# Rotations and squares through PSUM, transposes between score pairs, a fused last unit, and weighings in another order

### What does this kernel compute?

```python
q1, q2 = (_rope(q1, cos, sin), _rope(q2, cos, sin))
k1, k2 = (_rope(k1, cos, sin), _rope(k2, cos, sin))
s1 = jnp.einsum('bhtd,bhsd->bhts', q1, k1) * scale + mask
s2 = jnp.einsum('bhtd,bhsd->bhts', q2, k2) * scale + mask
a1 = jax.nn.softmax(s1, axis=-1)
a2 = jax.nn.softmax(s2, axis=-1)
diff = a1 - lam * a2
out = jnp.einsum('bhts,bhsd->bhtd', diff, v)
mean = jnp.mean(out, axis=(1, 3), keepdims=True)
var = jnp.var(out, axis=(1, 3), keepdims=True)
out = (out - mean) * jax.lax.rsqrt(var + EPS)
...
return out @ Wo
...
y = jnp.fft.irfft(kv_f * kernel_f, n=fft_size)[..., :L]
out = y + kv * D[None, None, None, :, None]
out = jnp.einsum('bijhl,bhil->bjhl', out, q_)
```

### What was edited?

Each rotation now multiplies its first half in place in PSUM, for all ten items. The square of the group norm is formed in PSUM. The factors are the reciprocals, of which the second of each pair is then multiplied by minus lambda. PE transposes unit k-3 between the two pairs of score products of unit k, no longer behind them. Half of the last unit's differences come from DVE in fused operations, where ACT scaled them. The weighings run through sequence 0 first, and PE, ACT and DVE have new orders behind the units. The diff is cut to its core.

```diff
-    IN_PLACE = 5
-    rot = m.sb("p0_rot", [P, 2, 2, T])
+    rot = m.sb("p0_rot", [P, 2, T])
...
-        if i < IN_PLACE:
-            nc.vector.tensor_tensor(ps[:, 0:T], ps[:, 0:T], trig[:, 0, :], ALU.mult).then_inc(roped, 1)
-            nc.vector.tensor_tensor(rot[:, i % 2, 1, :], ps[:, T:2 * T], trig[:, 1, :], ALU.mult).then_inc(roped, 1)
-        else:
-            nc.vector.tensor_tensor(rot[:, i % 2, :, :], ps[:, 0:2 * T].rearrange("p (a t) -> p a t", a=2), trig, ALU.mult)\
-                .then_inc(roped, 2)
+        nc.vector.tensor_tensor(ps[:, 0:T], ps[:, 0:T], trig[:, 0, :], ALU.mult).then_inc(roped, 1)
+        nc.vector.tensor_tensor(rot[:, i % 2, :], ps[:, T:2 * T], trig[:, 1, :], ALU.mult).then_inc(roped, 1)
 
     def add(dve, i):
         b, n = divmod(i, NW)
         dve.wait_ge(roped, 2 * i + 2)
-        plain = proj_ps[i % 2][:, 0:T] if i < IN_PLACE else rot[:, i % 2, 0, :]
         out = K[:, b, :] if n == 0 else Q[:, b, n - 1, :]
-        nc.vector.tensor_tensor(out, plain, rot[:, i % 2, 1, :], ALU.add).then_inc(added, 1)
+        nc.vector.tensor_tensor(out, proj_ps[i % 2][:, 0:T], rot[:, i % 2, :], ALU.add).then_inc(added, 1)
...
-            if i - 2 < IN_PLACE:
-                pe.wait_ge(added, i - 1)
-            else:
-                pe.wait_ge(roped, 2 * (i - 1))
+            pe.wait_ge(added, i - 1)
...
-    def act_scale_last(act):
-
-        u = N - 1
-        act.wait_ge(factor_done, 2 * u + 4)
-        act.wait_ge(diff_done, u - 1)
-        for r in range(R // 2, R):
-            last = nc.scalar.activation(scaled[:, u % 2, r, :], probs[:, u % 3, r, :], ACT.Copy,
-                                        scale=factor[:, u % 2, r:r + 1])
-        last.then_inc(last_scaled, 1)
-
...
+    def dve_factors(dve, u, first, end):
+
+        rows = slice(2 * first, 2 * end)
+        nc.vector.reciprocal(factor[:, u % 2, rows], sums[:, u % 2, rows]).then_inc(factor_done, 1)
+
+    def dve_signed(dve, u, first, end, n):
+
+        dve.wait_ge(factor_done, n)
+        late = factor[:, u % 2, :].rearrange("p (k h) -> p k h", h=2)[:, first:end, 1]
+        nc.vector.tensor_scalar(late, late, minus_lam[:, :], None, ALU.mult).then_inc(factor_done, 1)
+
     def dve_last_factors(dve, half):
 
-        u, rows = N - 1, slice(half * R // 2, (half + 1) * R // 2)
-        dve.wait_ge(exped, R * u + R // 2 * (half + 1))
-        nc.vector.reciprocal(recip[:, u % 2, rows], sums[:, u % 2, rows]).then_inc(factor_done, 1)
-        dve.wait_ge(factor_done, 2 * u + 2 * half + 1)
+        u, first, end = N - 1, half * KV0 // 2, (half + 1) * KV0 // 2
+        dve.wait_ge(exped, R * u + 2 * end)
         if half == 0:
             dve.wait_ge(scaled_done, u - 1)
-        nc.vector.tensor_tensor(factor[:, u % 2, rows], recip[:, u % 2, rows],
-                                sign[:, :, :].rearrange("p k h -> p (k h)")[:, rows], ALU.mult).then_inc(factor_done, 1)
+        dve_factors(dve, u, first, end)
+        dve_signed(dve, u, first, end, 2 * u + 2 * half + 1)
+
+    def dve_diff(dve, u, kvs, done):
+        pair = scaled[:, u % 2, 2 * kvs.start:2 * kvs.stop, :].rearrange("p (k h) t -> p k h t", h=2)
+        nc.vector.tensor_tensor(diff[:, u % 2, kvs, :], pair[:, :, 0, :], pair[:, :, 1, :], ALU.add).then_inc(done, 1)
+
+    def dve_last_diffs(dve):
+
+        u, kvs = N - 1, range(KV0 // 2, KV0)
+        plain = bank[3][:, 0:KV0 // 2 * T].rearrange("p (k t) -> p k t", k=KV0 // 2)
+        dve.wait_ge(factor_done, 2 * u + 4)
+        dve.wait_ge(turned, u - 1)
+        for at, kv in enumerate(kvs):
+            nc.vector.tensor_scalar(plain[:, at, :], probs[:, u % 3, 2 * kv, :], factor[:, u % 2, 2 * kv:2 * kv + 1], None,
+                                    ALU.mult).then_inc(last_plain, 1)
+        for at, kv in enumerate(kvs):
+            dve.wait_ge(last_plain, at + 1)
+            nc.vector.scalar_tensor_tensor(diff[:, u % 2, kv, :], probs[:, u % 3, 2 * kv + 1, :],
+                                           factor[:, u % 2, 2 * kv + 1:2 * kv + 2], plain[:, at, :], ALU.mult, ALU.add)\
+                .then_inc(last_diff, 1)
+
+    def dve_difference(dve, u):
+        dve.wait_ge(scaled_done, u + 1)
+        if u == N - 1:
+            dve_diff(dve, u, slice(0, KV0 // 2), diff_done)
+            return
+        if u >= 2:
+            dve.wait_ge(turned, u - 1)
+        dve_diff(dve, u, slice(0, KV0), diff_done)
...
-            nc.vector.reciprocal(recip[:, u % 2, :], sums[:, u % 2, :]).then_inc(factor_done, 1)
+            if u >= 2:
+                dve.wait_ge(scaled_done, u - 1)
+            dve_factors(dve, u, 0, KV0)
         if k < N - 1:
             dve_turn(dve, k - 4)
         if inside(k - 1) and k < N:
             u = k - 1
-            dve.wait_ge(factor_done, 2 * u + 1)
             if u == 0:
                 dve.wait_ge(p0["lam"], 6)
-                dve.wait_ge(env["ones_set"], 2)
-            if u >= 2:
-                dve.wait_ge(scaled_done, u - 1)
-            nc.vector.tensor_tensor(factor[:, u % 2, :], recip[:, u % 2, :],
-                                    sign[:, :, :].rearrange("p k h -> p (k h)"), ALU.mult).then_inc(factor_done, 1)
-        if inside(k - 2):
-            u = k - 2
-            dve.wait_ge(scaled_done, u + 1)
-            if u == N - 1:
-                dve.wait_ge(last_scaled, 1)
-            if u >= 2:
-                dve.wait_ge(turned, u - 1)
-            pair = scaled[:, u % 2, :, :].rearrange("p (k h) t -> p k h t", h=2)
-            nc.vector.tensor_tensor(diff[:, u % 2, :, :], pair[:, :, 0, :], pair[:, :, 1, :], ALU.add)\
-                .then_inc(diff_done, 1)
+            dve_signed(dve, u, 0, KV0, 2 * u + 1)
+        if inside(k - 2) and k < N:
+            dve_difference(dve, k - 2)
...
 
+            if at == 2:
+                pe_turn(pe, k - 3)
...
-    def pe(pe, k):
-        if inside(k - 3):
-            u = k - 3
+    def pe_turn(pe, u):
+        if inside(u):
             if u == 0:
                 pe.wait_ge(env["ident_in"], 16)
             if u >= 2:
                 pe.wait_ge(dT_done, u - 1)
             pe.wait_ge(diff_done, u + 1)
+            if u == N - 1:
+                pe.wait_ge(last_diff, KV0 // 2)
             for kv in range(KV0):
                 last = nc.tensor.transpose(dT_ps[u % 2][:, kv * T:(kv + 1) * T], diff[:, u % 2, kv, :], ident[:, :])
             last.then_inc(turned, 1)
...
+        square = square_ps[b]
         dve.wait_ge(moments_done, b + 1)
-        nc.vector.tensor_tensor(square[:, b, :], mean, mean, ALU.mult).then_inc(power_done, 1)
-        dve.wait_ge(power_done, 2 * b + 1)
-        nc.vector.tensor_tensor(power, power, square[:, b, :], ALU.add).then_inc(power_done, 1)
+        nc.vector.tensor_copy(square, mean).then_inc(power_done, 1)
+        dve.wait_ge(power_done, 3 * b + 1)
+        nc.vector.tensor_tensor(square, square, mean, ALU.mult).then_inc(power_done, 1)
+        dve.wait_ge(power_done, 3 * b + 2)
...
-    PARTS = [(0, 0, 0), (0, 1, 0), (1, 0, 0), (1, 1, 0), (0, 0, 1), (0, 1, 1), (1, 0, 1), (1, 1, 1)]
+    PARTS = [(0, 0, 0), (0, 0, 1), (0, 1, 0), (0, 1, 1), (1, 0, 0), (1, 0, 1), (1, 1, 0), (1, 1, 1)]
...
-            h0["act_scale_last"](act)
-            for u in range(4, 8):
-                h0["act_turn"](act, u)
+            h0["act_turn"](act, 4)
+            h0["act_turn"](act, 5)
+            cv["act_store"](act, 1)
+            h0["act_turn"](act, 6)
+            h0["act_turn"](act, 7)
+            cv["act_store"](act, 2)
+            cv["act_store"](act, 3)
+            mo["w_high"](act, 0)
             o0["act_normalise"](act, 0)
-            cv["act_store"](act, 1)
-            cv["act_store"](act, 2)
-            mo["w_high"](act, 0)
-            cv["act_store"](act, 3)
             cv["act_store"](act, 4)
+            cv["act_store"](act, 5)
             o0["act_normalise"](act, 1)
-            cv["act_store"](act, 5)
-            mo["w_high"](act, 1)
             cv["act_store"](act, 6)
             cv["act_store"](act, 7)
+            mo["w_high"](act, 1)
...
-            nc.vector.memset(env["sign"][:, :, 0:1], 1.0).then_inc(env["ones_set"], 1)
             pr["dve_first"](dve)
-            for k in range(h0["units"] + 2):
-                if k == 7:
-                    h0["dve_turn"](dve, 3)
+            for k in range(h0["units"]):
                 h0["dve_max"](dve, k)
                 for i in pr["items"].get(k, []):
                     pr["rotate"](dve, i)
                     pr["add"](dve, i)
                 if k == 6:
                     pr["dve_values"](dve)
-                if k == 8:
-                    h0["dve_last_factors"](dve, 1)
+                if k == 7:
+                    h0["dve_turn"](dve, 3)
                 h0["dve"](dve, k)
-                if k == 7:
-                    o0["dve_stats"](dve, 0)
-                    h0["dve_last_factors"](dve, 0)
-                    o0["dve_moments"](dve, 0)
-                if k == 8:
```

(85 more changed lines are left out.)

### What does the profiler show before the change?

One profiled execution on the slowest core, in us unless ns is written; L12 is line 12 of the kernel. 1 busy time (PEld: TensorE's weight loads), 2 busy tenths in 40 slices (PEclk: granted clock), 3 DMA queues, 4 the chain that ended last, 5 costly groups with the idle time before them and its releaser, 6 DMA issues.

```text
span 200.3 us, 4166 instructions; the slowest of 8 cores (197.7 to 200.3 us)
## 1 busy us (share of the span) xinstructions
PE 184.4 (92%) x1362; PEld 164.8 (82%) x1362; DVE 156.2 (78%) x398; ACT 113.1 (56%) x392; POOL 110.5 (55%) x123
## 2 busy tenths in 40 slices
PE   7999999689989799999999979999999999989890
PEld 7756755476979799999988979999999998878780
DVE  0477999944577376998668899999999977778864
ACT  2279879785852344443423966887788666117020
POOL 3336889720765259549705277677767783025222
PEclk9999999966999999999999999999999999999998
DMA  6975899991000189999505666898800000000001
GB/s 162 230 222 135 186 295 355 326 349 45 0 5 0 20 231 322 340 323 282 173 0 160 171 248 230 255 306 259 268 2 3 2 0 5 0 0 3 0 0 52
DMA packets 18133, 29.87 MB, mean 149 GB/s; under 512 B 2720, under 2 KB 7104, under 8 KB 18112
## 3 DMA queue, kind: packets, MB, share of 16 engines
q1 hardware_dynamic: 18112, 29.60, 48.5%
HBM read 29.31 MB, written 0.29 MB: 148 GB/s over the span
## 4 chain that ended last, share of the span: by engine, by line
PE 72%; DVE 15%; POOL 5%; issue 4%; ACT 2%; POOLq 0%; DVEq 0%
PE scores L104 21%; PE scores L93 6%; PE bank L1441 6%; PE bank L1032 5%; PE scores L1958 4%; PE bank L342 4%; PE scores L512 3%; POOL ln_rstd L188 3%; PE bank L1431 3%; PE scores L1412 3%; DVE a_negmax L434 2%; PE scores L1032 2%; DVE ln_stats L140 2%; DVE X L160 2%; PE bank L1421 2%
## 5 line engine op out<-in xcount | busy, mean ns | idle before, releaser
L1206 POOL TENSOR_TENSOR a_w_lo<-a_w_full,a_w_hi 128x512 fp32r<-128x512 f32 x16 | 21.2, 1327 | 6.8 <-ACT a_w_hi L1196 6.8
L427 ACT ACTIVATE a_probs<-scores,a_negmax 128x128 f32<-128x128 f32 x64 | 22.5, 384 | 3.7 <-DVE a_negmax L434 3.7
L875 POOL TENSOR_TENSOR m_w_lo<-m_w_raw,m_w_hi 128x1024 fp32r<-128x1024 f32 x8 | 19.0, 2378 | 6.7 <-ACT m_w_hi L867 5.7
L407 POOL TENSOR_TENSOR a_scaled<-a_probs,a_factor 128x1024 f32<-128x1024 f32 (+1 forms) x8 | 16.6, 2076 | 7.1 <-DVE a_factor L476 6.8
L1278 POOL TENSOR_TENSOR a_normed<-a_probs,a_recip 128x256 f32<-128x256 f32 x16 | 11.4, 709 | 16.4 <-DVE a_recip L1339 16.3
L188 POOL TENSOR_TENSOR ln_rstd<-ln_var_eps,minus_half 128x1 f32<-128x1 f32 x12 | 6.5, 550 | 25.1 <-DVE ln_var_eps L148 25.1
L1299 ACT ACTIVATE a_probs<-scores,a_negmax 128x128 f32<-128x128 f32 x32 | 11.5, 363 | 14.1 <-DVE a_negmax L1328 14.1
L916 ACT ACTIVATE m_act_g<-scores 128x256 f32<-128x256 f32 x16 | 6.1, 383 | 18.4 <-PE scores L104 15.4
L1958 PE MATMUL scores<-ones 128*128 128x128 f32 x106 | 14.8, 294 | 1.1 <-DVE sign L2105 1.1
L1958 PEld LDWEIGHTS scores<-ones 128*128 128x128 f32 x106 | 14.1, 210 | 1.2 <-DVE sign L2105 1.1
L1214 POOL TENSOR_TENSOR a_wv_lo<-a_wv_full,a_wv_hi 128x256 fp32r<-128x256 f32 x16 | 14.4, 899 | 0.0
(11 more groups left out here) (258 smaller groups left out, 602.8 us busy)
## 6 DMA issues: line engine op xcount, KB each, us to landing
a_w_raw<-in_a_w SPq DMA_DIRECT2D x10, 512.0 KB, 5.3
m_w_raw<-in_m_w SPq DMA_DIRECT2D x8, 512.0 KB, 15.1
a_w_more<-in_a_w SPq DMA_DIRECT2D x6, 512.0 KB, 6.0
a_o_raw<-in_a_wo SPq DMA_DIRECT2D x10, 256.0 KB, 4.0
c_toep<-c_rows_dram SPq DMA_DIRECT2D x1, 2048.0 KB, 13.2
m_w_down<-in_m_down SPq DMA_DIRECT2D x8, 256.0 KB, 14.0
a_wv_raw<-in_a_wv SPq DMA_DIRECT2D x4, 512.0 KB, 7.4
a_wv_more<-in_a_wv SPq DMA_DIRECT2D x4, 512.0 KB, 7.5
```

The source lines that it names most:

```text
L407: nc.gpsimd.tensor_tensor(scaled[:, u % 2, 0:n, :], probs[:, u % 3, 0:n, :], factor[:, u % 2, 0:n].unsqueeze(2).broadcast_to([P, n, T]), A ...
L427: nc.scalar.activation(probs[:, k % 3, r, :], s_all[k % 2][:, r * T:(r + 1) * T], ACT.Exp, bias=negmax[:, k % 2, r:r + 1], accum_out=sums[ ...
L875: nc.gpsimd.tensor_tensor(w_lo[:, e % RING, :, :], w_raw[:, e, :, :], w_hi[:, e % RING, :, :].bitcast(F32), ALU.subtract).then_inc(wlo_don ...
L1206: nc.gpsimd.tensor_tensor(w_lo[:, h % RING, :, :], w_full[:, h % 2, :, :], w_hi[:, h % RING, :, :].bitcast(F32), ALU.subtract).then_inc(wl ...
```

### What were the times without the change?

| what | before |
|---|---|
| time, median of 3 | 203.24 us (201.72 to 224.19) |
| profiled execution, its time | 202.08 us |
| its span (slowest core) | 200.3 us |
| span of the 8 cores | 197.7 to 200.3 us |
| PE busy | 184.4 us, 92% |
| DVE busy | 156.2 us, 78% |
| ACT busy | 113.1 us, 56% |
| POOL busy | 110.5 us, 55% |
| granted PE clock, tenths, 40 slices | 9999999966999999999999999999999999999998 |

### Faster or slower?

The edit cost 5.4% of the run time.

The changed kernel took 215.47 us (median of 6 runs, 213.57 to 237.37), the kernel before 202.81 us in the same comparison. The ratio is 1.0545 with a 95% interval of 1.0501 to 1.0589: slower by 5.5%, about 11 us. In three of the six executions of the changed kernel (217.20, 217.93 and 237.37 us) and in the one of 224.19 us of the kernel before a die ran slower, and the ratio leaves these out; the other three of the changed kernel took 213.57 to 213.75 us.

What follows compares the result with a forecast made beforehand. The prediction took PE and DVE as both nearly full in the steps over the units, on a path running into PE-bound experts. Its terms, +5 - 3.2, gave about +2 us: 205.2 us, range 201.0 to 208.8 us.

Steps and rivals of the forecast that it cites:

- The new wait: Steps over the units: DVE waits for four transposes and half the scores, some 1.2 us in each of five, 6 us more.
- The clock in the steps: Steps over the units: four transposes priced at about 0.5 us, half the scores at 0.75 us, with no clock fall forecast.
- The copy of unit 3: Steps over the units: moving this copy behind the maxima takes another 0.5 us off.
- The gain of the clock behind the units: Behind the units: convolution products before the transposes hold PE's clock, about 1.7 us less on output product and transposes.
- The fused last unit and the shorter way to the norms: Behind the units: these two together should give 1 us, an estimate.
- The weighings: Behind the units: weighings in order of sequence, whose sums then overlap, give 0.5 us, an estimate.
- The rotations: Steps over the units: PSUM adds about 0.15 us in five items but ends stretching beside POOL, net 0.6 us less.
- The sum: Whole kernel: +5 us by the end of the last unit's exponentials, -3.2 us behind the units, about +2 us.

### Why was the prediction wrong?

I forecast 205.2 us, with a range of 201.0 to 208.8 us, and the most weight on no change. The median was 215.47 us, and the ratio says slower by 5.5%.

**The main cause.** PE now transposes the difference of unit k-3 between the two score pairs of unit k. DVE makes that difference as its last work before the maxima of unit k, which need the second pair. So each step runs in series: difference, four transposes, half of the scores, maxima. DVE idles 1.4 to 1.5 us in front of the maxima at full clock, and 2.5 us at half clock; the profile page counts 11.6 us of idle time there against 2.7 us before. With the transposes alone put back, the kernel took 205.37 us, 1.65% above the kernel before and not 5.45%. With the transposes alone moved in the kernel before, it took 210.24 us, 4.2% above. With the transposes left between the pairs, but of a unit whose difference was one step old, it took 206.07 us, 1.8% above.

**The new wait.** I forecast 1.2 us in each of five steps, 6 us. The mechanism was right, and so nearly was its size at full clock: with only this move made, a core that kept its clock needed 5.3 us more for these steps.

**The clock in the steps.** This step of the prediction failed. It priced all of PE's work in the steps at the full clock, though the wait makes PE idle: 0.9, 0.9 and 1.4 us in steps 3 to 5 on the slowest core, where the trace before had it busy nearly all the time. In the changed kernel all eight cores fell to the lower of the two levels (0.50 of full speed, 1.2 of 2.4 GHz) for a part of the time from 26 to 50 us. With filler products on PE in these waits the level stayed at 1.00 on all cores. With only the transposes moved, the steps took 3.3 us more on a core that fell to half clock than on one that kept the full clock. The Trainium skill, in "TensorE: Matmul & The Clock Gate", Part 1: The HAM clock gate, says that "the default state is throttled, and activity releases the throttle", and the trace agrees: the level fell after steps with these waits, and stretches in which it neither rises nor falls read 0.50 or 1.00.

**The copy of unit 3, 0.5 us less.** I forecast that the steps would lose the time of this copy of transposed differences, as DVE makes it behind the last maxima. They didn't: with only the rotations changed the steps took 17.4 us, and with the whole change but the transposes 17.3 us, as the last maxima then waited 0.42 us for the scores. Instead PE waited for the copy before the first value products, 1.42 us with the transposes put back and 2.04 us in the changed kernel, where it hadn't waited before. In the changed kernel these products took 1.94 us on all cores, at half clock, against 1.07 us before.

**The gain of the clock behind the units, 1.7 us.** I forecast that PE, with convolution products laid before the transposes, would make the output product and the transposes of the last units at full clock. On the slowest core of the changed kernel they did run at full clock (1.99 and 1.04 us), but there was little to win. The product of 2.94 us and the transposes of 1.91 us that I had read in the kernel before were those of its slowest core, core 6, whose mean clock was 0.979; the other seven had 0.994 to 0.997, and on core 3 the product took 1.99 us. The span of core 6 was only 0.6 us above the next (200.3 against 199.7 us), so no more than about that could be won.

**The fused last unit and the shorter way to the norms, 1 us.** The sign was wrong. From the last maxima to the first residual it took 16.45 us on the median core against 12.5 us, and 15.8 us in a run whose clock was held full by filler products on PE, so 3.3 us of it is order. In that run the last difference was ready 7.8 us after the last maxima, against 7.6 us before, so the fused operations won nothing. The averages of sequence 0 came 3.2 us later (9.2 against 6.0 us after the last maxima), because DVE now takes the moments of sequence 0 behind the factors and differences of the last units. Besides, the scale and shift of sequence 0 now stand behind the statistics of sequence 1, and the residual of sequence 0 behind the variance of sequence 1, so sequence 0 waits for the values and averages of sequence 1. The second residual then follows 1.3 us sooner, which leaves 2 us. With the transposes back and the output product of sequence 0 put earlier besides, the kernel took 206.47 us, 1.2% above the kernel before, where 1.65% was measured with the transposes back alone, and the two can't be told apart: on cores at full clock the product came 1.3 us sooner, but the residual, which still waited for the averages of sequence 1, only 0.2 us. How much each of the orders costs in time stays open, as they weren't put back one by one.

**The weighings, 0.5 us less.** I forecast this from weighing sequence 0 first. Right: the convolution's first residual came 0.55 us sooner. But their sums now end sooner too, the filler products behind them run sooner, and PE then waits 1.83 us for the second norm, where it waited 1.19 us before. On five of the eight cores the experts began at the lower clock, and on a sixth it fell right behind their first products: over all cores their first down products came 9.1 us after the first products (median) against 8.1 us before, so the 0.5 us was lost again. In the four experiments with the new orders behind the units this clock loss showed on 3 to 8 of the eight cores; in the kernel before and the two experiments with its orders, on none. No run put the weighings back alone.

**The rotations, 0.6 us less.** Right, by the timelines: the steps took 17.4 us against 17.9 us with the rotations alone changed. By time it can't be seen, with a ratio of 1.0005 (0.9952 to 1.0058).

**The sum.** Forecast were +5 in the steps and -3.2 behind them. On the median core it was +7.0 in the steps, +2.3 from there to the convolution's residuals (4.0 - 1.3 - 0.6 + 0.2) and +1.4 up to the experts' down products, 10.7 us. So the steps brought most of the loss, but the forecast missed them by only 2.0 us; by 6.9 us it missed what lies behind the units, where it counted on 3.2 us less and 3.7 us more were measured.

### What carries over to other kernels?

When work is moved on one engine in a loop of several engines, ask how old its input is there: put ahead of what another engine waits for, work whose input was made one step ago cost nothing here, and work whose input had just been made put the engines in series. Price a new wait of TensorE twice, once for the wait and once with its work at half clock, since the slowest core sets the time and may be the one that lost its clock. When an order is changed, follow each input of the first result that the next stage needs: here the moments of sequence 0 slipped behind the last unit, and its averages came 3.2 us later. And before counting on the clock to be recovered, look at every core: the page shows the slowest one, and its loss may be its own.

### What did the runs show of the hardware?

One op of the change kept its contention. The last factors were a product of two tensors in SBUF, of which the first took 0.86 us in the kernel before, while POOL multiplied, and the second 0.16 us. The change made it an operation with one tensor, 128x2 elements, and a scalar per partition. The timeline of DVE in the changed kernel has it twice:

```profile
49.55 0.23 DVE L439 TENSOR_SCALAR a_factor<-a_factor,minus_lam 128x2 f32<-128x2 f32 x1
...
49.89 1.03 DVE L439 TENSOR_SCALAR a_factor<-a_factor,minus_lam 128x2 f32<-128x2 f32 x1
```

The timeline of POOL there:

```profile
46.86 2.27 POOL L397 TENSOR_TENSOR a_scaled<-a_probs,a_factor 128x1024 f32<-128x1024 f32 x1 [2.98 <-DVE a_factor L439]
49.86 1.04 POOL L397 TENSOR_TENSOR a_scaled<-a_probs,a_factor 128x512 f32<-128x512 f32 x1 [0.73 <-DVE a_factor L433]
```

The same operation takes 0.23 us with POOL idle and 1.03 us when it starts with POOL's 1.04 us multiplication and ends with it, while the rotation's addition with one operand in PSUM kept its 0.29 us in every step; with the transposes put back one of them, at 22.61 us on core 3, ran beside an operation of POOL from 22.60 to 23.21 us and took 0.29 us too. The Trainium skill, in "GPSIMD Engine Reference", 1. Specifications, names two kinds of VectorE instruction that contend with GpSimd at SBUF, those with two SBUF inputs and those in a 2-port perf mode; these rows would fit the second, though no trace shows an instruction's mode.
